# Separate row buffers per chunk, one buffer for the spread inverses, and feed-forward pieces in other steps

### What does this kernel compute?

```
x: (16, 1024, 256) float32
xn = layernorm(x)                                  # per row, eps 1e-5
q, k, v = xn @ Wq, xn @ Wk, xn @ Wv                # 16 heads of 16, 4 groups of k and v
s = softmax(q k^T / 4) v, heads joined, @ Wo       # 1024 x 1024 scores per head
h = silu(xn @ wg^T) * (xn @ wu^T)                  # hidden 768, int weights / 127
g = silu(h @ wd^T)
out = x + s * g
```

### Which lines change?

The normalised rows and both their parts get a buffer for each chunk, so the loads of `rows_t` and the splits stand at other places: both chunks of the first batch ahead of everything; the second chunk of each later batch is loaded in its fourth half-step (steps 24 to 31) and split at step 25; the first chunk of the next batch is loaded in the fifth half-step and split at step 49. The second chunk's products start at step 32, with its first `hidden_values` put after the first chunk's last `gate_tile`. The inverses spread over heads have one buffer for both halves, and its load waits for the scaling before.

```
-                                          ((39, 40, 42, 43, 45, 46, 48, 49, 51, 52, 54, 55), (60, 61, 62, 63))]):
+                                          ((32, 33, 40, 42, 43, 45, 46, 48, 50, 51, 53, 54), (59, 61, 62, 63))]):
...
-        inv_wide = sb("inv_wide", [P, HALVES, 2, BANK])
+        inv_wide = sb("inv_wide", [P, 2, BANK])
...
-        rows_t = sb("rows_t", [P, KD, BANK])
-        rows_high = sb("rows_high", [P, KD, BANK], F16)
-        rows_low = sb("rows_low", [P, KD, BANK], F16)
+        rows_t = sb("rows_t", [P, CHUNKS, KD, BANK])
+        rows_high = sb("rows_high", [P, CHUNKS, KD, BANK], F16)
+        rows_low = sb("rows_low", [P, CHUNKS, KD, BANK], F16)
...
                 sp.wait_ge(inv_sent, 16 * (HALVES * b + half + 1))
+                sp.wait_ge(norm_done, HALVES * b + half + norm0)
...
             def load_xn(b, chunk):
-                if not (isinstance(b, int) and b + chunk == 0):
-                    sp.wait_ge(s_filled, piece_use(b - 1 + chunk, ("up", 1 - chunk, KH - 1)) + 1)
-                sp.dma_start(rows_t[:], xn_v[b, chunk]).then_inc(rows_in, 16)
+                if not (isinstance(b, int) and b == 0):
+                    sp.wait_ge(s_filled, piece_use(b - 1, ("up", chunk, KH - 1)) + 1)
+                sp.dma_start(rows_t[:, chunk], xn_v[b, chunk]).then_inc(rows_in[chunk], 16)
...
                             sp.dma_start(x_b[:], x_v[b]).then_inc(residual_in, 16)
-                        if hs == HALF_STEPS // 2:
+                        if hs == HALVES + 1 and not first:
                             load_xn(b, 1)
-                        if hs == HALF_STEPS - 1 and not last:
+                        if hs == HALF_STEPS // 2 and not last:
                             load_xn(b + 1, 0)
...
                 for s in range(SLOTS):
...
+                    if s == 25 and not first:
+                        split_xn(b, 1)
+                    if s == 49 and not last:
+                        split_xn(b + 1, 0)
                     kind, chunk, n = PIECES.get(s - 1, (None, 0, 0))
-                    if kind == "up":
+                    if kind == "up" and (chunk, n) != (1, 0):
                         hidden_values(b, chunk, n)
-                        if n == KH - 1 and chunk == 0:
-                            split_xn(b, 1)
-                        if n == KH - 1 and chunk == 1 and not last:
-                            split_xn(b + 1, 0)
                     if kind == "down":
                         gate_tile(b, chunk, n)
+                        if chunk == 0 and n == QT - 1:
+                            hidden_values(b, 1, 0)
```

More of the change, by code:

```diff
@@ L694, in attend @@
         s_read = sem("s_read")
-        rows_in = sem("rows_in")
+        rows_in = [sem("rows_in0"), sem("rows_in1")]
         rows_high_done = sem("rows_high_done")
@@ L714, in attend @@
         stored = sem("stored")
-        read0, av0, copied0, summed0, stored0, y0, o_sent0, h0, gate0 = S_BANKS, NR, 1, 1, 16, KT, 16, 2, 2
+        read0, av0, copied0, summed0, stored0, y0, o_sent0, h0, gate0, norm0 = S_BANKS, NR, 1, 1, 16, KT, 16, 2, 2, 1
         block = ctx.enter_context(nc.Block())
@@ L748, in spread_inverses @@
                 sp.wait_ge(inv_sent, 16 * (HALVES * b + half + 1))
+                sp.wait_ge(norm_done, HALVES * b + half + norm0)
                 for k in range(2):
                     heads = slice(k * HEADS // 2, (k + 1) * HEADS // 2)
-                    sp.dma_start(inv_wide[:, half, k],
+                    sp.dma_start(inv_wide[:, k],
                                  inverses[b, half, heads].unsqueeze(1).to_broadcast([HEADS // 2, HEAD_DIM, BANK])
@@ L789, in batch @@
                             sp.dma_start(x_b[:], x_v[b]).then_inc(residual_in, 16)
-                        if hs == HALF_STEPS // 2:
+                        if hs == HALVES + 1 and not first:
                             load_xn(b, 1)
-                        if hs == HALF_STEPS - 1 and not last:
+                        if hs == HALF_STEPS // 2 and not last:
                             load_xn(b + 1, 0)
-            load_xn(0, 0)
+            for chunk in range(CHUNKS):
+                load_xn(0, chunk)
             sp.dma_start(wo[:], w_o.rearrange("(k p) n -> p k n", p=P)).then_inc(wo_in, 16)
@@ L850, in feed_forward @@
                     if large:
-                        products = [(ffn_views(w_full, KD, KH)[w][:, k, hid], rows_t[:, k]) for k in range(KD)]
+                        products = [(ffn_views(w_full, KD, KH)[w][:, k, hid], rows_t[:, chunk, k]) for k in range(KD)]
                     else:
-                        products = [(ffn_views(w_half, KD, KH)[w][:, k, hid], part[:, k])
+                        products = [(ffn_views(w_half, KD, KH)[w][:, k, hid], part[:, chunk, k])
                                     for k in range(KD) for part in (rows_high, rows_low)]
@@ L872, in project @@
                 pe.wait_ge(maxima.ring_free, use - (0 if settled else 1) + ring0)
-                pe.wait_ge(norm_done, HALVES * b + hq + 1)
+                pe.wait_ge(norm_done, HALVES * b + hq + 1 + norm0)
                 for k in range(2):
@@ L1045, in _ @@
             pool.sem_inc(gate_done, gate0)
+            pool.sem_inc(norm_done, norm0)
             def add_x(b, hq, use):
@@ L1057, in normalise @@
                 pool.wait_ge(inv_in[half], 2 * 16 * (b + 1))
-                nc.gpsimd.tensor_tensor(o_b[:, half], o_b[:, half], inv_wide[:, half], ALU.mult).then_inc(norm_done, 1)
+                nc.gpsimd.tensor_tensor(o_b[:, half], o_b[:, half], inv_wide[:], ALU.mult).then_inc(norm_done, 1)
             def split_xn(b, chunk):
                 n = CHUNKS * b + chunk
-                pool.wait_ge(rows_in, 16 * (n + 1))
+                pool.wait_ge(rows_in[chunk], 16 * (b + 1))
                 for k in range(KD):
-                    nc.gpsimd.tensor_tensor(rows_high[:, k], rows_t[:, k], zeros[:], ALU.add).then_inc(rows_high_done, 1)
+                    nc.gpsimd.tensor_tensor(rows_high[:, chunk, k], rows_t[:, chunk, k], zeros[:],
+                                            ALU.add).then_inc(rows_high_done, 1)
                 for k in range(KD):
                     pool.wait_ge(rows_high_done, KD * n + k + 1)
-                    nc.gpsimd.tensor_tensor(rows_low[:, k], rows_t[:, k], rows_high[:, k],
+                    nc.gpsimd.tensor_tensor(rows_low[:, chunk, k], rows_t[:, chunk, k], rows_high[:, chunk, k],
                                             ALU.subtract).then_inc(rows_low_done, 1)
@@ L1120, in _ @@
             pool.wait_ge(zeros_done, 1)
-            split_xn(0, 0)
+            for chunk in range(CHUNKS):
+                split_xn(0, chunk)
             batch(0, True, False)
```

### Where does the old version spend its time?

How to read it: one execution, slowest core, us unless ns; L and a number is a source line. 1 busy time by engine, 2 the same in 40 slices (tenths; PEclk the granted TensorE clock), 3 DMA queues, 4 the chain that set the end, 5 groups by cost and what they waited for, 6 DMA issues and landing times.

```text
span 3884.1 us, 73597 instructions
## 1 busy us (share of the span) xinstructions
PE 3344.0 (86%) x20867; PEld 1030.0 (27%) x20867; DVE 2741.5 (71%) x2995; ACT 2676.0 (69%) x5281; POOL 1732.0 (45%) x1517
## 2 busy tenths in 40 slices
PE   8959889798979879788997988899797889979797
PEld 4522222222222222222222222222222222222222
DVE  7778677676867767676776767687676768767681
ACT  4528767676767767676775767677576767757685
POOL 2213445344454535445453544545354454435454
PEclk9969999999999989998998999999998999989998
DMA  8951112122211112221211122121112212111111
GB/s 270 284 132 41 45 46 58 49 61 53 68 37 55 48 51 58 57 64 37 65 42 53 53 61 59 37 67 45 53 50 60 58 37 67 45 54 53 57 39 43
DMA packets 294597, 253.89 MB, mean 65 GB/s; under 512 B 126592, under 2 KB 246656, under 8 KB 294272
## 3 DMA queue, kind: packets, MB, share of 16 engines
q1 hardware_dynamic: 294272, 249.56, 22.2%
HBM read 155.06 MB, written 93.32 MB: 64 GB/s over the span
## 4 chain that ended last, share of the span: by engine, by line
issue 39%; POOL 31%; PE 14%; DVE 3%; ACT 2%; DMA 2%; SPq 1%; POOLq 1%; ACTq 0%; DVEq 0%
POOL h_high L1083 5%; POOL gate_tanh L1079 5%; POOL up_part L1076 5%; POOL h_t L1083 5%; POOL h_low L1085 5%; PE psum L865 4%; PE psum L828 3%; PE psum L821 3%; DVE minus_max L162 3%; PE psum L875 2%; POOL y_b L1052 2%; PE psum L133 2%; POOL sum_tanh L1091 1%; ACT probs L974 1%; POOL rows_high L1065 1%
## 5 line engine op out<-in xcount | busy, mean ns | idle before, releaser
L162 DVE TENSOR_REDUCE minus_max<-psum 128x1 f32<-128x1024 f32 x2048 | 2431.6, 1220 | 920.5 <-PE psum L133 913.1
L974 ACT ACTIVATE probs<-psum 128x512 f32<-128x512 f32 x4096 | 2168.2, 609 | 484.7 <-PE psum L821 464.4
L821 PE MATMUL psum<-q_stack,k_stack 50*128 50x512 f16 x4096 | 1258.1, 389 | 434.6 <-ACT sum_half L965 363.4
L133 PE MATMUL psum<-k_stack,q_stack 48*128 48x512 f16 x4096 | 1102.4, 391 | 29.0 <-DVE minus_max L162 16.6
L865 PE MATMUL psum<-probs,v_ones 128*32 128x512 f32 x8192 | 1098.9, 609 | 10.3 <-ACT o_sum L944 2.3
L821 PEld LDWEIGHTS psum<-q_stack,k_stack 50*128 50x128 f16 x4096 | 287.3, 94 | 1640.2 <-ACT probs L974 947.3
L1076 POOL TENSOR_TENSOR up_part<-up_part,gate_half 128x512 f32<-128x512 f32 x192 | 244.3, 1272 | 631.2 <-ACT up_part L959 631.2
L964 ACT ACTIVATE sum_tanh<-psum 128x256 f32<-128x256 f32 x128 | 49.0, 383 | 505.9 <-POOL gate_b L1094 404.8
L1065 POOL TENSOR_TENSOR rows_high<-rows_t,zeros 128x512 f16<-128x512 f32 x64 | 79.3, 1260 | 614.0 <-DMA rows_t<-xn_rows 614.0
L828 PE MATMUL psum<-rows_high,w_half 128*128 128x512 f16 x768 | 296.1, 386 | 12.3 <-ACT probs L974 2.3
L828 PE MATMUL psum<-rows_low,w_half 128*128 128x512 f16 x768 | 292.1, 380 | 0.0
(11 more groups left out here) (76 smaller groups left out, 2036.5 us busy)
## 6 DMA issues: line engine op xcount, KB each, us to landing
q_stack<-q_parts SPq DMA_DIRECT2D x768, 64.0 KB, 2.4
outputs<-o_sum SPq DMA_DIRECT2D x128, 256.0 KB, 2.0
x_t<-x SPq DMA_DIRECT2D x32, 512.0 KB, 5.1
xn_rows<-xn_t SPq DMA_DIRECT2D x32, 512.0 KB, 3.2
q_parts<-parts SPq DMA_DIRECT2D x64, 256.0 KB, 3.3
rows_t<-xn_rows SPq DMA_DIRECT2D x32, 512.0 KB, 3.5
x_b<-x SPq DMA_DIRECT2D x16, 1024.0 KB, 8.1
o_b<-outputs SPq DMA_DIRECT2D x64, 256.0 KB
```

The lines of the kernel that those rows point to most:

```text
L133: ins = pe.matmul(self.psum[:, self.ring_bank(at) + tile], self.q_stack[rows, g, half, j, queries], self.k_stack[rows, g, tile * BANK:(til ...
L162: self.nc.vector.tensor_reduce(self.minus_max[:, half, unit:unit + 1], self.psum[:, bank:bank + 2].rearrange("p a n -> p (a n)"), AX.X, AL ...
L821: pe.matmul(psum[:, score_use(0, s, j) % S_BANKS], maxima.k_stack[rows, g, kt * P:(kt + 1) * P], maxima.q_stack[rows, g, half, HEAD_AT[j]] ...
L974: nc.scalar.activation(probs[:, kt % NR, j], psum[:, score_use(0, s, j) % S_BANKS], ACT.Exp, scale=SCORE_SCALE).then_inc(s_read, 1)
```

### How long did it take before?

| What | Before |
|---|---|
| Median of three timed runs | 3884.93 us |
| Profiled execution, its own time | 3886.15 us |
| Span of the profile | 3884.1 us |
| Busy: TensorE / VectorE / ScalarE / GpSimd | 86% / 71% / 69% / 45% |
| ScalarE `sum_tanh` waiting for GpSimd `gate_b` | 404.8 us, 31 times |
| GpSimd `rows_high` waiting for the DMA into `rows_t` | 614.0 us, 32 times |
| Landing of a transfer: `rows_t` (512 KB) / `x_b` (1024 KB) / `out` (1024 KB) | 3.5 / 8.1 / 5.3 us after its issue |

### Faster or slower?

New time over old: 0.9662, so faster.

The changed kernel takes 3757.64 us (median of four runs, 3747.14 to 3758.91) against 3889.21 us for the kernel before in the same comparison: a ratio of 0.9662, 95% interval 0.9645 to 0.9679. Its profiled execution took 3756.8 us, with a span of 3755.0 us against 3884.1.

A forecast was written before the change was run, and what follows sets the result against it. The prediction took ScalarE to set the pace in the attention part, with two full stops a batch; 255 + 9.8 - 78 = 187 us less gave about 3698 us, range 3640 to 3745.

The forecast's parts named there:

- the stop in the middle would move and grow: Middle of 15 batches: ScalarE stops about 15 us before its sixth gate piece in place of 9.8, losing 78 us.
- rows that are issued late and behind the residual's 2 MB: SyncE's second-chunk rows: issued about 1936 behind 2 MB, landing about 1945, for a split at step 25.
- the size: Whole kernel: 255 + 9.8 - 78 = 187 us less, about 3698 us.
- removes the cause of the stop at the end of a batch: Batch end: next rows loaded in the fifth half-step, long before step 49, give back 15 x 17.0 = 255 us.
- the range that was forecast: Whole kernel: 3640 to 3745 us around the predicted 3698 us.
- the grown stop: Middle of 15 batches: about 15 us in place of 9.8, a loss of 15 x 5.2 = 78 us.
- 9.8 in the middle of the first: Middle of the first batch: its rows are loaded ahead, which gives another 9.8 us.
- the moved pieces cost the same work: Second chunk's pieces at their new steps: the same work as before, with no term in the sum.

### Why was the prediction right in its direction and wrong in its size?

The kernel became faster because the 17 us in which everything stood still at the end of each batch are gone. There GpSimd had waited for the next batch's rows, with ScalarE's gate tile behind that wait; the step with this stop fell from 20.12 to 3.49 us in the mean batch, 248 us over 15 batches. Two losses took part of that back: a longer stop in the middle of 15 batches (89 us) and slower steps at the end of ScalarE's loop (36 us over 14 passes). With this part of the change alone, the middle of the batch left as it was, the kernel took 3664.42 us, against 3757.64 with the whole change and 3889.21 without it.

**Right: the stop in the middle would move and grow.** The prediction put the new stop at 15 us before the sixth gate piece, in place of 9.8; it is 14.7 us in 15 batches. The reason, rows that are issued late and behind the residual's 2 MB, held too: with the second chunk's rows loaded one half-step earlier, and the split at the same place in GpSimd's order, the stop vanished and the kernel took 3505.29 us, 252 less. With the rows issued in the same half-step but ahead of the 2 MB of the residual, the stop was 8.9 us and the time 3669.83 us: about 4.6 us of the stop were the queue behind the 2 MB, 1.3 the earlier issue within the step, and the rest stays with the late step. The Trainium skill says, in "DMA: Bandwidth & Descriptors", section "Queues, rings and completion order", that each DMA engine consumes the descriptors of a ring in order; the trace agrees: the 512 KB behind the 2 MB land 8.7 us after their issue on average (in the batch shown 1.2 us after the residual ahead of them), and 4.1 us after it in the run with the rows ahead.

**Wrong: the size.** The prediction summed 187 us, the two profiles differ by 129.1. The 58 us that are missing, by the step lengths of all batches in the two traces:

- About 34 us at the end of ScalarE's loop, for which the sum had no term. This is the step that failed: the prediction took it that loading the next rows earlier removes the cause of the stop at the end of a batch and gives back its whole length, 15 x 17.0 us, and it charged nothing for what the stop had covered. The step with the stop did give back 16.6 us, but the three steps around the loop's end grew from 12.67 to 15.42 us in the mean batch: 36.4 us over the 14 loop ends, less 2.3 won where the loop is first entered. Without this loss the kernel would by this count have come out at about 3724 us, within the range that was forecast. The load of the spread inverses (512 KB) used to run while everything stood still; with the stop gone it runs at the loop's end. There ScalarE's gap between its last piece and the next batch's first exponential grew from 2.24 to 3.95 us on average; step 63, which holds it, grew by 0.7 only, as it no longer has the slow restart behind the stop. And TensorE is slow after the gap: its granted clock in the next 8 us fell from 0.98 to 0.62 on average, and steps 0 and 1 together grew from 5.75 to 7.81 us. With the sums inverted two steps earlier, so that this load was over before, the gap was 2.32 us, the clock 0.82, steps 0 and 1 took 6.85 us, and the kernel took 3729.11 us, 28.5 less. Why the clock does not come all the way back is open. In the kernel before it had fallen during the stop (0.50 in the 4 us around its end) and was up again after the loop's end.
- About 11 us in the middle. The prediction charged the grown stop at 5.2 us to all 15 later batches, 78 us; it cost 5.5 us in each of 14 and 12.5 in the last, 89 in all. In the last batch the old stop in the middle was almost nothing: its step was 5.2 us long where the mean batch had 12.79. There the new stop, 14.2 us, was nearly all loss.
- About 9 us in the size of the stops that went: 248 us for 255 at the ends of 15 batches, and 8.0 for 9.8 in the middle of the first.
- About 3 us ahead of the first batch, where both chunks are now split: the first exponential starts at 289.7 us for 286.7. Part of this may be chance, since with the same lead-in it started at 289.1 to 292.2 in the other runs. The last 1 us is spread over the other steps.

**Right: the moved pieces cost the same work.** Outside the stops and the loop's end the steps of the mean batch add up to the same time within 0.1 us, though single steps differ by up to 1.7. Slow steps behind a stop are in both sums, behind the old stop before and behind the new one after; in the run with the rows loaded one half-step earlier, which has neither stop, the same steps take 1.8 us less.

What ScalarE waits for at the loop's end is shown in part. Nothing of the program releases it: the trace names "issue". In all 14 passes of the kernel before, of the changed one and of the one with the earlier inverses, the first score tile is ready 2.3 to 5.1 us before the first exponential, and nearly the whole gap lies on ScalarE's sequencer between the loop's branch and the instruction after it: 2.1 to 2.4 us before, 2.9 to 4.6 in the changed kernel, 2.2 to 2.6 with the earlier inverses. Where the loop is first entered, with no branch taken, there is no gap in any of these traces. So the wait is for the branch, and a data transfer beside it makes it longer. Why it does is an inference. In each of these gaps one 8 KB packet on an instruction queue starts 1.7 to 2.1 us before the first exponential. It starts 0.4 to 0.7 us after ScalarE's last instruction where no data is in flight, and 1.2 to 2.8 us after it beside the inverses' load. That fits a fetch of the loop's first instructions that is held up among data packets; whose instructions the packet holds the trace does not say. The Trainium skill says, in "Runtime: NRT & Kernel Launch", section "Instruction fetch mechanics", that a taken branch to a page not held forces a DMA fetch before execution goes on; the gaps behind every taken branch of this loop agree with it. No run changed the loop itself.

### What carries over to other kernels?

When a whole pipeline stands still at one place, list what runs during the stop at no cost: transfers, loop ends, slow clocks. It will run beside something else once the stop is gone, and belongs in the sum. A load that moves to an earlier place is only early if it lands before its user's turn: here the rows were issued in step 27, behind 2 MB, for a split at step 25. Issuing them ahead of the 2 MB was worth 88 us, and one half-step earlier 252, more than the whole change. And count the first and the last batch by themselves, since they have other loads in front.

### What did the hardware show that was not expected?

The gap at the end of ScalarE's loop depends on the DMA traffic in it: 2.13 to 2.48 us in the kernel before, 2.96 to 4.68 in the changed kernel with 512 KB in flight, 2.22 to 2.65 with that load moved away. In the kernel before the profile put it down to TensorE, as in these lines of ScalarE's timeline:

```profile
1845.38 0.38 ACT L965 ACTIVATE sum_half<-psum 128x256 f32<-128x256 f32 x1
1848.01 2.06 ACT L974 ACTIVATE probs<-psum 128x512 f32<-128x512 f32 x4 [2.25 <-PE psum L821]
```

In the changed kernel the same gap is named "issue", and in both the scores had been ready for over 2 us. A name that fits is no proof that the engine named was late.

TensorE's granted clock moved with the stops, and this too was in no sum. In the changed kernel's windows around the loop's end it is 1.00 up to 1770 us, with TensorE busy for 2.39 of the last 4 us, and 0.79 in the 8 us that follow, a mean of its two levels, 2.4 and 1.2 GHz; over all 14 loop ends it is 0.57 to 0.79 there, where the kernel before has 1.00 at 13 of 14. The scores' multiplications take about 0.56 us in step 1 of the changed kernel's mean batch, against 0.38 in most other steps.
